# A cross-attention kernel: the next input's layer norm on ScalarE moves from unit 1 to unit 2

### What does this kernel compute?

```python
# x, ctx: (32, 64, 512) f32; H = 16 heads, M = 4, dk = 8
def xattn(q, k, v):
    qh, kh, vh = (proj(t, W, b) for ...)          # y = t @ W.T + b, seen as (b, H, s, dk, M)
    qh, kh, vh = (t + 0.1 * amp * einsum('bhsdi,hij->bhsdj', t, interference) for t in (qh, kh, vh))
    scores = einsum('bhqdm,bhkdm->bhqkm', qh, kh) / sqrt(dk)
    weights = softmax(scores, axis=3)              # over the keys
    out = einsum('bhqkm,bhkdm->bhqdm', weights, vh)
    return out.reshape(b, s, dm) @ Wo.T + bo
x = x + xattn(layernorm(x), ctx, ctx)
x = x + ffn(layernorm(x))                          # h @ W.T + b, and a LoRA branch of the rank that a gate picks
```

### What was edited?

In the groups 1 to 6 ScalarE runs the two instructions that apply the layer norm to the next group's input not at the end of unit 1, behind the exponential and the high part of the attention output, but in unit 2, between the fills of `SLOTS[0]` (`c0`, `c1`, the high parts of the context) and those of `SLOTS[1]` (`k0`, `k1`, the key products). Group 0 (`ZERO`) keeps it in unit 1, and the last group has none. The waits are the same.

```diff
+            def norm_x(it):
+
+                act.wait_ge(fill_done, it.done(it.names[0]))
+                ln_apply(0, it.g + 1, x_sb, xn)
+
...
-                    for name in it.slots[0][u] + it.slots[1][u]:
+                    for name in it.slots[0][u]:
+                        do_fill(it, name)
+                    if u == 2 and it.prep and it.post:
+                        norm_x(it)
+                    for name in it.slots[1][u]:
                         do_fill(it, name)
                     act.wait_ge(shifted_done, g * UG + (u + 1))
...
-                    if u == 1 and it.prep:
-
-                        act.wait_ge(fill_done, it.done(it.names[0]))
-                        ln_apply(0, g + 1, x_sb, xn)
+                    if u == 1 and it is ZERO:
+                        norm_x(it)
```

### Where does the old version spend its time?

The page is one execution under the profiler, slowest core; times in us unless marked ns, Lnnn a source line. Parts: engine busy times, 40 slices in busy tenths (PEclk is TensorE's granted clock), DMA queues, the critical chain, the costliest instruction groups (busy, mean ns, idle before and its releaser), DMA issues.

```text
span 606.3 us, 13829 instructions
## 1 busy us (share of the span) xinstructions
PE 529.6 (87%) x5918; PEld 465.8 (77%) x5918; DVE 420.7 (69%) x1086; ACT 196.6 (32%) x381; POOL 147.7 (24%) x114
## 2 busy tenths in 40 slices
PE   4787789798989899989989898989998998968965
PEld 4677678677978788778977797878877997757854
DVE  4944857668686768767686868676876867676643
ACT  2432344224422343153322442234315332231211
POOL 0504410407040512233040704051222404050010
PEclk9858899898999899998999899989999899997897
DMA  6720002002000200011000200020000000000000
GB/s 218 260 69 1 1 2 71 2 1 70 2 1 36 72 1 3 36 36 36 2 36 1 70 2 2 37 70 2 3 36 1 1 3 36 2 0 2 2 36 35
DMA packets 12629, 19.64 MB, mean 32 GB/s; under 512 B 3541, under 2 KB 3541, under 8 KB 12569
## 3 DMA queue, kind: packets, MB, share of 16 engines
q1 hardware_dynamic: 9928, 13.52, 6.9%
q10 hardware_dynamic: 2640, 5.24, 2.4%
HBM read 14.57 MB, written 4.19 MB: 31 GB/s over the span
## 4 chain that ended last, share of the span: by engine, by line
PE 68%; DVE 18%; ACT 8%; DMA 3%; issue 3%; POOL 0%; SPq 0%; ACTq 0%; DVEq 0%; POOLq 0%
PE fill L1008 38%; PE s_exp L1169 10%; PE o_ps L1108 7%; ACT prob L607 3%; PE s_exp L1168 3%; DVE qk_masked L742 3%; DVE qk_masked L740 2%; PE turn L1155 2%; DMA xbo_pair<-in_L_xattn_Wo_dram 2%; ACT xn L538 2%; DVE actT_lo L707 2%; DVE top L903 2%; DVE cT_lo L707 2%; PE turn L1114 1%; PE fill L1083 1%
## 5 line engine op out<-in xcount | busy, mean ns | idle before, releaser
L607 ACT ACTIVATE prob<-s_exp 128x1024 f32<-128x1024 f32 x64 | 65.7, 1027 | 165.6 <-PE s_exp L1169 165.4
L433 POOL TENSOR_TENSOR k_top<-qk,chan_mask 128x1024 fp32r<-128x1024 f32 x32 | 65.1, 2034 | 211.8 <-ACT qk L516 174.4
L903 DVE TENSOR_REDUCE top<-s_max 128x16 f32<-128x1024 f32 x64 | 78.0, 1219 | 34.6 <-PE s_max L1124 34.6
L1169 PE MATMUL s_exp<-qk_masked 64*128 64x128 f32 x1024 | 94.0, 302 | 0.0
L1169 PEld LDWEIGHTS s_exp<-qk_masked 64*128 64x128 f32 x1024 | 80.7, 192 | 1.1
L1108 PEld LDWEIGHTS o_ps<-v_blk,prob 128*64 128x64 f32 x2048 | 65.8, 139 | 17.8 <-issue 9.2
L1108 PE MATMUL o_ps<-v_blk,prob 128*64 128x18 f32 x2048 | 72.1, 213 | 4.7 <-ACT prob L607 4.6
L472 POOL TENSOR_TENSOR x_y<-x_y,bf_row 128x512 f32<-128x512 f32 x16 | 20.0, 1272 | 201.9 <-DVE x_y L803 182.8
L1168 PE MATMUL s_exp<-shift,pick 64*128 64x128 bf16 x512 | 59.0, 220 | 6.2 <-DVE shift L916 6.1
L516 ACT ACTIVATE qk<-fill,bqk 128x256 f32<-128x256 f32 x64 | 28.6, 473 | 103.4 <-PE fill L1008 103.4
L740 DVE TENSOR_TENSOR qk_masked<-qk,chan_mask 128x1024 f32<-128x1024 f32 x32 | 48.6, 1520 | 11.7 <-ACT qk L516 11.7
(11 more groups left out here) (182 smaller groups left out, 1224.5 us busy)
## 6 DMA issues: line engine op xcount, KB each, us to landing
x_in<-in_x_dram SPq DMA_DIRECT2D x8, 512.0 KB, 3.6
c_in<-in_ctx_dram SPq DMA_DIRECT2D x8, 512.0 KB, 3.5
out_dram<-x_y SPq DMA_DIRECT2D x7, 512.0 KB, 2.7
qk<-in_L_xattn_Wk_dram ACTq DMA_DIRECT2D x1, 1024.0 KB, 5.0
qk_masked<-in_L_xattn_Wq_dram ACTq DMA_DIRECT2D x1, 1024.0 KB, 6.1
v_blk<-in_L_xattn_Wv_dram ACTq DMA_DIRECT2D x1, 1024.0 KB, 9.5
xbo_pair<-in_L_xattn_Wo_dram ACTq DMA_DIRECT2D x1, 1024.0 KB, 12.1
x_y<-in_L_ffn_W_dram ACTq DMA_DIRECT2D x1, 1024.0 KB, 14.7
```

The source lines that it names most:

```text
L433: nc.gpsimd.tensor_tensor(k_top[b % 2][:], k_sb[par][:, :, toks].unsqueeze(2).broadcast_to([P, KC, M, S]), chan_mask[:].unsqueeze(1).unsqu ...
L607: nc.scalar.activation(prob[:].rearrange("p a b c n -> p (a b c n)"), s_exp[:].rearrange("p a b c n -> p (a b c n)"), ACT.Exp, scale=SCALE)\
L903: nc.vector.tensor_reduce(top[:, :, 0:2 * M], s_max[:].rearrange("p r k m s -> p r (k m) s"), AX.X, ALU.max)\
L1169: last = mm(dst, k_chan[b % 2][rows, kb, 2 * mp:2 * mp + 2].rearrange("p m s -> p (m s)"), q_par[b % 2][rows, kb].rearrange("p a s -> p (a ...
```

### How fast was the old version?

| | |
|---|---|
| median of 3 runs | 607.86 us (607.44 to 610.55) |
| the profiled execution | 608.12 us, of which the span of the trace is 606.3 us |
| mean granted TensorE clock | 0.938 of full speed |
| busy: TensorE matmul | 529.6 us, 87% |
| busy: VectorE | 420.7 us, 69% |
| busy: ScalarE | 196.6 us, 32% |
| busy: GpSimd | 147.7 us, 24% |
| the chain that ended last | TensorE 68%, VectorE 18%, ScalarE 8%, DMA 3%, issue 3% |

### What was predicted before the run?

Where the change acts, ScalarE was taken to hold up TensorE, with VectorE the next limit. Gains of 8.4 us (wait) and some 8 us (clock), 16 us at most, less 3 us, gave 595 us, range 590.5 to 600.5 us.

### Did it help?

The edit cost 2.2% of the run time.

After the change the kernel takes 622.91 us (median of 4 runs, 618.95 to 625.7), before it 609.14 us (four runs, the three shown ahead and one more). The ratio is 1.0222, with a 95% interval of 1.0153 to 1.0292. The profiled execution has a span of 622.6 us against 606.3 us, and its mean granted clock is 0.908 against 0.938.

A forecast was written before the change was run, and what follows sets the result against it.

The forecast's parts named there:

- a wait on the path: Unit 2, ahead of the context's high-part copies: first term, 1.40 us less wait in each of six groups, 8.4 us in all.
- the key products ran at 1.00: Unit 2: second term, pause shrinks to about 0.5 us, key products at full clock; some 8 us in all counted.
- VectorE would be the next limit: Unit 2 masks and next maximum: VectorE's idle time caps the second term at 2.1 us in one group, about 1.2 elsewhere.
- a new pause would open ahead of the query products: Ahead of the query products: VectorE's lateness opens a pause, covered by the 3 us taken off together with mask overlap.
- the deduction of 3 us: Taken off the 16 us for earlier masks meeting GpSimd's masking and for a new pause ahead of the query products.
- The sum: Both terms over six groups: 8.4 us less wait plus some 8 us from faster key products, 16 us at most.
- The rival: New pause halves the query products' clock (1.7 us a group), key products stay at 0.50: 610 us; slower had chance 0.03.

### Why was the prediction wrong?

It forecast 595 us, within 590.5 to 600.5 us, and gave "slower" 3 chances in 100. The kernel became slower, 622.91 against 609.14 us. (Below, a unit is one half of the heads of one sequence, the time of a unit runs from one exponential of the softmax to the next, and a group is eight units.)

**Main cause.** Once the key products started earlier and ran at the full clock, VectorE's masks of the keys and queries started while GpSimd was at its own masks, and took 3.94 instead of 2.66 us. VectorE came late to the next score maxima, TensorE stood idle for 1.21 and 0.90 us in unit 3, and its granted clock fell to 0.50 over the query products. Unit 3 grew from 7.73 to about 12.03 us in all six groups, 25.8 us, more than the 18.6 us that unit 2 won. The rest of the loss, 9.0 us in the profile, is a lower clock in unit 7 (below). Two runs show both links of the chain in unit 3. With GpSimd made to wait until VectorE had masked, unit 3 took 7.73 us again and the whole kernel 593.93 us, 0.9756 of the kernel before. With the masks left as they were and only spare transposes, whose result nobody uses, on TensorE in those pauses, unit 3 took 9.36 us and the kernel 604.59 us. So of the 4.3 us a group, 2.7 us are the clock and 1.6 us are VectorE's lateness.

**What held.** The layer norm in front of the context's high parts was a wait on the path. Moving it shortened the pause from 1.93 to 0.53 us, the key products ran at 1.00, and unit 2 fell from 10.65 us (11.85 in one group) to 7.73 us. Unit 2 alone won 18.6 us over the six groups. That VectorE would be the next limit, and that a new pause would open ahead of the query products, was also foreseen.

**The step that failed** is the deduction of 3 us for "masks that come earlier meet more of GpSimd's own masking" and for the new pause. It was mis-sized, and the clock was left out of it: in place of 3 us, unit 3 lost 25.8 us, 9.8 us of them by VectorE's lateness and 16 us by the clock. The sum counted on VectorE's next maximum starting earlier by 3.5 us in one group and by 2.6 us in the others, 16 us in all. Counted from the exponential of unit 1, it started 2.3 us earlier in that one (9.76 instead of 12.07 us on) and about 1.1 us in the others (9.76 instead of 10.77 to 10.87 us on), some 8 us in all, and the lower clock behind it then took 16 us. With GpSimd made to wait it started 7.95 us on, 2.8 to 2.9 us earlier than before in five groups and 4.1 us in one: the room that had been counted on was there without the overlap. The two masks took 2.42 and 1.52 us, 3.94 together, against 1.87 us with GpSimd held back and 2.66 us before. They therefore ended only 0.12 us earlier than before, relative to unit 1, where 1.4 us had been counted on. VectorE's idle time ahead of the maxima (2.12 us in the one group; 0.82 to 0.92 us in the others, where 1.2 us had been worked out) was taken as room into which masks could move at their old price. The timeline of the kernel before has the start and the length of GpSimd's masks, 5.4 us behind the exponential of unit 1 in all six groups, and they stayed there: they did not hang on the moved wait, so the overlap could have been worked out.

**The rival** of the prediction, 610 us, named the right mechanism, a lower clock over the query products, but tied it to key products that still ran at 0.50. The key products ran at 1.00 and the query products fell all the same. It priced the fall at 1.7 us; with the `s_exp` matmuls behind the products it was 2.7 us.

**Not foreseen at all** was unit 7. Nothing in it was touched and its pause is as long as before (1.14 to 1.16 us in both kernels), yet it took 9.76 us instead of 8.26 us in all six groups of the profile, 9.0 us of the 16.3 us. With spare transposes in that pause alone, unit 7 took 8.26 us in all six, so it is the pause that lets the clock fall. Why it fell six times in this profile and not once in that of before is open. The six are not six separate trials: from one unit 7 to the next this profile has 68.24 to 68.26 us each time, and the clock falls at the same places in each group. The other three runs of the kernel after have mean granted clocks of 0.908, 0.918 and 0.913 against 0.908 here, so the number of falls need not be the same in each.

### What carries over to other kernels?

When a wait is removed, follow every engine that was held up behind it to the next point where it shares something, and set its new start against the start of the instructions that do not move; the idle time ahead of it is no free room if the neighbour is busy there. A pause on TensorE has two prices, its own length and what the lower clock costs behind it, and moving a pause from one place to another can raise the second: here a pause of 1.93 us in unit 2 cost 18.6 us over six groups against one of 0.53 us, and pauses of 1.21 and 0.90 us in unit 3 cost 25.8 us. Spare transposes that nothing waits for are a quick way to tell the two prices apart, if every unit is measured again: with the pause of unit 7 filled and nothing else, unit 3, which had taken about 12.03 us in all six groups, took between 9.36 and 12.03 us.

### What did the runs show of the hardware?

**VectorE and GpSimd took turns.** In the kernel after, VectorE's first mask started at 280.39 us while GpSimd's ran until 281.73 us, and it ended at 282.81 us, 1.08 us after it, about as long as it takes alone (1.19 to 1.22 us). GpSimd's next mask started at 281.66 us and took 2.05 instead of 1.04 us, ending at 283.71 us, 0.90 us after VectorE's; VectorE's second ended at 284.25 us, 0.54 us later (0.68 us alone), and GpSimd's following one took 2.33 instead of 1.89 us, ending 1.75 us after that. The times fit if each of the four waited until the one before it had ended; the end of each then comes 0.11 to 0.14 us sooner than its length alone would have it. The Trainium skill states such a rule in "SBUF — State Buffer", section "Who interferes with whom" and the summary of the page: a VectorE instruction with both inputs in SBUF contends with a GpSimd instruction that reads SBUF, and the one that comes second is held until the first is done. Both engines' masks read two tiles in SBUF here, and the times above agree with the rule.

**A pause of the same length did or did not bring the clock down.** In unit 7, with a pause of 1.14 to 1.16 us, the clock fell in none of six groups in the profile before, in six after, in three each with VectorE's masks moved to unit 3 and with GpSimd made to wait (the same three groups in both), in three in the kernel before with spare work in unit 2, and in four in the kernel after with spare work in unit 3. A fall cost 1.5 us (9.76 against 8.26 us). The window in the kernel after, group 2, behind that pause:

```profile
250.00:251.00 1.00, 0.39 (x14) 0.28 (x10) 1.00 (x2) 0.00 (x0) 0.95 (x1) 1.00 0.00 0
251.00:252.00 1.00, 0.47 (x3) 0.46 (x4) 1.00 (x4) 0.00 (x0) 0.00 (x0) 1.00 0.00 0
252.00:253.00 1.00, 1.00 (x6) 0.90 (x5) 0.92 (x4) 0.00 (x0) 0.00 (x0) 0.51 0.00 0
```

The clock fell when TensorE was at work again. The Trainium skill says in "TensorE: Matmul & The Clock Gate", section "What's actually happening", that the window in which activity is judged is "free-running" and does not start with the kernel, so that the moment of a change varies. The mix of fallen and unfallen units within one kernel agrees with that; no run here controls the phase, so it is not shown as the cause of the six falls after.

**Transposes held the clock.** The pauses of unit 3 were filled with nothing but transposes, between the matmuls that were there before, and unit 3 then took 9.35 to 9.37 us in six groups out of six, in each of two kernels. In unit 7 ten transposes did the same, 8.26 to 8.31 us in six out of six, also in two kernels.
